# Second feed-forward projection as seven half-size products per tile, on eight cores

## The edit

A tile's second projection is a product of h (512 rows x 4096) and W (4096 x 1024). It is cut into 2 x 2 quarters: h by rows (256) and features (2048), W by features (2048) and columns (512). Instead of eight products of quarters it makes seven, of sums and differences of quarters, and adds each with its sign into one or two quarters of the result (Strassen's scheme). So:

- TensorE makes 7 products of 2 x 16 matmuls with 512 columns for each tile.
- VectorE makes five sums or differences of quarters of h for each tile (`cb`, 128 x 4096 bf16 each, two buffers), and 24 scaled additions of 128 x 512 from PSUM into `xr` where it had 4 of 128 x 1024.
- The seven weight factors are made once, in pass 1: for each pair of W_proj blocks VectorE adds five additions of 128 x 512 bf16 behind the two quantised blocks, and one store of 7 x 128 x 512 takes the place of two stores of 128 x 1024. `qo` is one buffer there.
- The seven factors don't stay in SBUF: they are 14 pieces of 128 x 4096 bf16 (1 MB), loaded for each tile anew into 8 buffers. The first 8 are loaded by SyncE, all others are begun by ScalarE, which waits for TensorE to have done with the buffer.
- PSUM of pass 2 is eight banks of 512; the order of loads of `xr`, stores of y and layer norms is changed to suit.

```diff
+PRODUCTS = [
+    (3, [(0, 1, 1), (1, 1, 1)]),
+    (4, [(0, 0, 1), (1, 0, 1)]),
+    (1, [(0, 1, 1), (0, 0, -1)]),
+    (2, [(0, 0, 1), (1, 1, 1)]),
+    (6, [(0, 0, 1)]),
+    (0, [(1, 0, 1), (1, 1, -1)]),
+    (5, [(1, 1, 1)]),
+]
+COMBOS = [((0, 0), (0, 1), 1), ((0, 0), (1, 1), 1), ((0, 1), (1, 1), -1), ((1, 0), (1, 1), 1),
+          ((1, 0), (0, 0), -1)]
...
-    WpjT = [sb2(f"WpjT{i}", [128, 8 * D], BF16) for i in range(4)]
+    piece = [sb2(f"piece{i}", [128, KH // 2 * 512], BF16) for i in range(NPC)]
+    cb = [sb2(f"cb{i}", [128, KH * 256], BF16) for i in range(2)]
...
+    def load_piece(e, q):
...
+            p, hf = (q - NPC) // 2, q % 2
+            if hf == 0:
+                e.wait_ge(p_pc, p + 1)
+            else:
+                e.wait_ge(p_h2, 2 * p + 2)
+        e.dma_start(out=piece[q % NPC][:], in_=wpq_d[PRODUCTS[q // 2 % NP][0], q % 2]
+                    ).then_inc(d_pc[q % NPC], 16)
...
+    def pe_product(e, t, p):
...
+        if p == 0:
+            e.wait_ge(a_g, NFC * t + KH)
...
+        if p == 1:
+            e.wait_ge(a_g, NFC * (t + 1))
+        if p >= 2:
+            e.wait_ge(v_cb, NCB * t + p - 1)
+        for hf in range(2):
+            q = 2 * g + hf
+            if g < NP * NT1 - 1:
+                e.wait_ge(d_pc[q % NPC], 16 * (q // NPC + 1))
...
+            for s in range(2):
+                if hf == 0 and p >= 4:
+                    e.wait_ge(v_r2, last_upd(t, p - 4, s))
+                elif hf == 0 and p < 2 and t > 0:
+                    e.wait_ge(v_r2, last_upd(t - 1, p + 4, s))
+                for k in range(8 * hf, 8 * hf + 8):
+                    mm = pe_term(e, t, p, s, k)
...
+    def pe_term(e, t, p, s, k):
+
+        if p < 2:
+            fc = k + KH * p
+            a = h_sb[:, fc * T1 + 256 * p + 128 * s:fc * T1 + 256 * p + 128 * s + 128]
+        else:
+            a = cb[p % 2][:, k * 256 + 128 * s:k * 256 + 128 * s + 128]
+        w = piece[(2 * (NP * t + p) + k // 8) % NPC]
+        return e.matmul(pM(p, s)[:], a, w[:, k % 8 * 512:k % 8 * 512 + 512],
+                        start=(k == 0), stop=(k == KH - 1))
...
@@ in dve_block, pass 1
+            if odd == 0:
+                e.wait_ge(d_qs[0], 16 * (16 + k))
+                e.wait_ge(d_qs[1], 16 * 16)
...
+            sums = ([(3, 1, 2, OP.add), (4, 8, 2, OP.subtract), (5, 0, 1, OP.subtract),
+                     (7, 0, 2, OP.add)] if odd else [(6, 1, 8, OP.add)])
+            for out, a, b, op in sums:
+                e.tensor_tensor(qo[:, out * 512:out * 512 + 512], qo[:, a * 512:a * 512 + 512],
+                                qo[:, b * 512:b * 512 + 512], op).then_inc(v_cq, 1)
...
@@ sp_jobs, pass 1
+            elif j % 2 == 1:
+                k = (j - 32) // 2
+                e.wait_ge(v_cq, NCB * (k + 1))
+                e.dma_start(out=wpq_d[:, k // (KH // 2), :, k % (KH // 2) * 512:
+                                      k % (KH // 2) * 512 + 512].transpose([1, 0, 2]),
+                            in_=qo[:, 512:8 * 512].rearrange("p (m x) -> p m x", x=512)
+                            ).then_inc(d_qs[0], 16)
...
+    def dve_combo(e, t, i):
...
+        if i >= 2:
+            e.wait_ge(p_h2, 2 * (NP * t + i) + 2)
...
+        e.tensor_tensor(cb[i % 2][:].rearrange("p (f i) -> p f i", i=256), quarter(*a), quarter(*b),
+                        OP.add if sign > 0 else OP.subtract).then_inc(v_cb, 1)
...
+    def dve_update(e, t, p, s):
...
+            e.scalar_tensor_tensor(xh, pM(p, s)[:], svm[:, 1:2] if sign > 0 else svm[:, 2:3], xh,
+                                   OP.mult, OP.add, accum_out=R2(col, gr) if last else None
+                                   ).then_inc(v_r2, 1)
...
@@ vector_prog, pass 2
+        for t in range(NT1):
+            for i in range(2):
+                dve_combo(e, t, i)
...
+            for p in range(NP):
...
+                for s in range(2):
+                    dve_update(e, t, p, s)
+                if p == 4:
+                    for s in range(2):
+                        dve_mean2(e, CPT * t + s)
+                if 2 <= p <= 4:
+                    dve_combo(e, t, p)
...
@@ scalar_prog, pass 2
+            for p in range(NP):
+                for hf in range(2):
+                    load_piece(e, 2 * (NP * t + p) + hf + NPC)
+                if p == 4:
+                    for s in range(2):
+                        act_square(e, CPT * t + s)
+                    for s in range(2):
+                        act_std(e, CPT * t + s)
```

More of the change, by code:

```diff
@@ L30 @@
 NRING = 3
+KH = NFC // 2
+NPC = 8
+PRODUCTS = [
[7 more added lines that the diff above has]
+]
+NP = len(PRODUCTS)
+NUPD = 2 * sum(len(u) for _, u in PRODUCTS)
+COMBOS = [((0, 0), (0, 1), 1), ((0, 0), (1, 1), 1), ((0, 1), (1, 1), -1), ((1, 0), (1, 1), 1),
+          ((1, 0), (0, 0), -1)]
+NCB = len(COMBOS)
 MAGIC = 12582912.0
@@ L154, in build_program @@
     wst = [sb1(f"wst{i}", [128, 1024], F32) for i in range(NRING)]
-    qo = [sb1(f"qo{i}", [128, 1024], BF16) for i in range(2)]
+    qo = sb1("qo", [128, 9 * 512], BF16)
+    loraN0 = sb1("loraN0", [128, D], BF16)
     loraW = sb1("loraW", [128, FF], BF16)
[L158 to L161, removed]
+    pad0 = sb1("pad0", [128, 480], BF16)
     q_sb = [q_e, sb1("q_sb1", [128, H * T1], BF16)]
@@ L266, in pass1_done, with quantised, upd_no, last_upd @@
             e.wait_ge(d_x1[i], 4 * NCH)
-        for i in range(2):
-            e.wait_ge(d_qs[i], 8 * NJ)
+        quantised(e)
+    def quantised(e):
+        e.wait_ge(d_qs[0], 8 * NJ)
+        e.wait_ge(d_qs[1], 4 * NJ)
+    def upd_no(t, p, s, u):
+        return (NUPD * t + 2 * sum(len(PRODUCTS[i][1]) for i in range(p))
+                + s * len(PRODUCTS[p][1]) + u + 1)
+    def last_upd(t, p, s):
+        return upd_no(t, p, s, len(PRODUCTS[p][1]) - 1)
+    def half_done(t, hi, col, s, p_end=NP):
+        found = [upd_no(t, p, s, u) for p in range(p_end)
+                 for u, (a, b, _) in enumerate(PRODUCTS[p][1]) if (a, b) == (hi, col)]
+        return found[-1] if found else 0
+    def row_done(gr):
+        t, ic = gr // CPT, gr % CPT
+        return max(half_done(t, ic // 2, col, ic % 2) for col in range(2))
     def sync_prog(e):
@@ L295, in sync_prog @@
                     e.wait_ge(v_ring, 2 * NJ + NB)
-                    for i in range(2):
-                        e.wait_ge(d_qs[i], 8 * NJ)
+                    quantised(e)
                     sp_x1T(e, 0)
                 if n == NSLOT:
-                    load_wpj(e, 0)
+                    for q in range(2):
+                        load_piece(e, q)
                 if c == NCH - 1 and s == 4:
                     e.wait_ge(p_o, NCH)
-                    load_wpj(e, 1)
+                    for q in range(2, 4):
+                        load_piece(e, q)
                 sp_jobs(e, n)
-        load_wpj(e, 2)
+        for q in range(4, 6):
+            load_piece(e, q)
         e.wait_ge(p_wo, 2 * NCH)
[L307 to L313, removed]
+        for q in range(6, NPC):
+            load_piece(e, q)
+        for t in range(NT1):
+            sp_x1T(e, t + 1)
+            if t + 1 < NT1:
+                for ic in range(CPT):
+                    load_xr(e, CPT * (t + 1) + ic)
         gr = NCH - 1
@@ L426, in gpsimd_prog @@
                     pool_xf(e, c // CPT + 2)
[L427 to L430, removed]
+                for t in range(2):
+                    if n == NSLOT - 34 + 8 * t:
+                        for i in range(4):
+                            e.wait_ge(d_x1[i], 16 * (t + 1))
+                        pool_xb(e, t)
                 if n == NSLOT - 12:
@@ L453, in gpsimd_prog @@
         pass1_done(e)
-        for gr in range(NCH):
-            if gr == 0:
+        for t in range(NT1):
+            if t == 0:
                 e.wait_ge(d_bp, 16)
[L457 to L462, removed]
+            elif t + 1 < NT1:
+                pool_xb(e, t + 1)
+            for gr in range(CPT * t, CPT * t + CPT):
+                e.wait_ge(d_yr[gr % 4], 16 * (gr // 4 + 1))
+                e.tensor_tensor(xr[gr % 4][:], xr[gr % 4][:], bpb[:], OP.add).then_inc(g_xb, 1)
+            for gr in range(CPT * t, CPT * t + CPT):
+                if gr < NCH - 1:
+                    store_y(e, gr)
     def pool_wo(e):
@@ L666, in tensor_prog @@
                 n = NFC * t + fc
-                if t == 1 and fc < 4:
-                    e.wait_ge(v_r2, fc // 2 + 1)
-                if n >= 4:
+                if t > 0 and fc < 4:
+                    e.wait_ge(v_r2, last_upd(t - 1, 3 if fc < 2 else 6, fc % 2))
+                elif n >= 4:
                     e.wait_ge(a_g, n - 3)
-                pe_h(e, n, pF(n))
-            if t == 0:
-                pe_y_first(e)
-                continue
[L675 to L685, removed]
-                    mm.then_inc(p_h2, 1)
+                pe_h(e, n, pF(n)[:])
@@ L888, in dve_last @@
[L888 to L903, removed]
+        if j >= 32:
```

(135 more changed lines are left out.)

129 lines of the change are left out of this document (61 added, 68 removed).

## The program it belongs to

```python
x = layernorm(x + attn(x))          # chunked linear attention, RMS norm, Wo
h = qat_lora_linear(x, W_fc, b_fc, A_fc, B_fc)         # 1024 -> 4096
h = gelu(h)
h = qat_lora_linear(h, W_proj, b_proj, A_proj, B_proj) # 4096 -> 1024
x = layernorm(x + h)

def qat_lora_linear(x, W, b, A, B):
    Wq = fake_quant_weight(W)       # round(W / scale) * scale, 8 bits, one scale per tensor
    return x @ Wq.T + b + 2 * (x @ A.T) @ B.T
```

## Where the time went without the edit

| | |
|---|---|
| median of the timed runs | 2884.59 us |
| fastest timed run | 2884.50 us |
| the profiled execution, by the same clock | 2872.23 us |
| span of its slowest core in the profile | 2870.7 us (other cores from 2853.1) |
| PE busy | 2810.8 us, 98% |
| DVE, ACT, POOL busy | 908.9, 933.0, 479.2 us |
| chain that ended last | PE 92%, DMA 5%, DVE 1% |
| granted TensorE clock, mean by core | 0.995 to 0.998 |
| DMA | 335.20 MB, mean 117 GB/s |

### One profiled run, no edit

One profiled execution on the slowest core, in us unless ns is written; L12 is line 12 of the kernel. 1 busy time (PEld: TensorE's weight loads), 2 busy tenths in 40 slices (PEclk: granted clock), 3 DMA queues, 4 the chain that ended last, 5 costly groups with the idle time before them and its releaser, 6 DMA issues.

```text
span 2870.7 us, 40929 instructions; the slowest of 8 cores (2853.1 to 2870.7 us)
## 1 busy us (share of the span) xinstructions
PE 2810.8 (98%) x14470; PEld 1326.4 (46%) x14470; DVE 908.9 (32%) x1820; ACT 933.0 (33%) x1587; POOL 479.2 (17%) x437
## 2 busy tenths in 40 slices
PE   6999999999999899999999999999999999999999
PEld 2454545445445454444444444444444444444444
DVE  2677876666666553100100100101101001001001
ACT  2333333333333246133233142232232242332331
POOL 1211212332332221200100101101101101101001
PEclk9999999999999999999999999999999999999999
DMA  9999989999988967511311312212113113113101
GB/s 181 193 228 225 239 192 193 206 199 210 192 199 211 180 185 217 140 52 44 89 42 47 88 30 59 74 42 62 59 37 81 59 30 88 49 40 89 45 30 45
DMA packets 299383, 335.20 MB, mean 117 GB/s; under 512 B 209760, under 2 KB 231520, under 8 KB 298624
## 3 DMA queue, kind: packets, MB, share of 16 engines
q1 hardware_dynamic: 255904, 218.03, 31.6%
q0 software_dynamic: 43136, 114.27, 16.9%
q10 hardware_dynamic: 144, 0.26, 0.0%
HBM read 237.58 MB, written 100.66 MB: 118 GB/s over the span
## 4 chain that ended last, share of the span: by engine, by line
PE 92%; DMA 5%; DVE 1%; issue 1%; SPq 0%; ACT 0%; POOL 0%; DVEq 0%; ACTq 0%; POOLq 0%
PE pF L696 29%; PE pP L682 29%; PE pR L547 12%; PE pR L552 7%; PE pR L605 7%; DMA o2f<-ap 2%; PE pR L696 2%; PE pF L716 1%; DMA WvT<-wvT 1%; PE pP L716 1%; PE pA L593 1%; PE pA L590 1%; PE pS L581 1%; PE pA L564 1%; DMA wpq<-qo 1%
## 5 line engine op out<-in xcount | busy, mean ns | idle before, releaser
L696 PE MATMUL pF<-x_fm,WfcT 128*128 128x512 bf16 x3856 | 834.9, 379 | 0.0
L682 PE MATMUL pP<-WpjT,h_sb 128*128 128x512 bf16 x3840 | 831.2, 379 | 0.0
L696 PEld LDWEIGHTS pF<-x_fm,WfcT 128*128 128x128 bf16 x3856 | 377.2, 98 | 455.1 <-issue 0.4
L682 PEld LDWEIGHTS pP<-WpjT,h_sb 128*128 128x128 bf16 x3840 | 375.7, 98 | 453.1
L998 ACT ACTIVATE h_sb<-pF,bfc_sb,svm 128x512 bf16<-128x512 f32 x482 | 372.5, 777 | 407.1 <-PE pF L696 406.7
L525 POOL DMA_DIRECT2D y<-xr x63 | 36.1, 573 | 1499.0 <-DVE xr L919 1499.0
L1053 ACT ACTIVATE junk<-xr 128x1024 bf16<-128x1024 f32 x63 | 66.5, 1055 | 607.5 <-DVE xr L879 607.5
L917 DVE RECIPROCAL rows<-rows 128x1 f32<-128x1 f32 x63 | 10.3, 164 | 799.2 <-ACT rows L1070 799.2
L547 PE MATMUL pR<-x_fm,WqT 128*128 128x512 bf16 x1024 | 237.1, 381 | 24.6 <-ACT WqT L1076 24.6
L879 DVE SCALAR_TENSOR_TENSOR xr<-pP,svm,xr 128x1024 f32<-128x1024 f32 x61 | 78.3, 1284 | 565.2 <-PE pP L682 565.2
L605 PE MATMUL pR<-WoT,o2f 128*128 128x512 bf16 x1024 | 243.5, 381 | 8.6 <-DMA o2f<-ap 8.6
(11 more groups left out here) (104 smaller groups left out, 1922.2 us busy)
## 6 DMA issues: line engine op xcount, KB each, us to landing
xr<-x SPq DMA_DIRECT2D x64, 512.0 KB, 7.1
wst<-wfcT SPq DMA_DIRECT2D x64, 512.0 KB, 6.7
x1s<-xr POOLq DMA_DIRECT2D x64, 512.0 KB, 7.0
wst<-wprojT SPq DMA_DIRECT2D x64, 512.0 KB, 5.8
xr<-x1s SPq DMA_DIRECT2D x64, 512.0 KB, 3.6
y<-xr POOLq DMA_DIRECT2D x63, 512.0 KB, 3.0
x1b<-x1s POOLq DMA_DIRECT2D x16, 1024.0 KB, 9.1
x_fm<-xT POOLq DMA_DIRECT2D x15, 1024.0 KB, 19.8
```

Of the source, the lines that this page charges most:

```text
L682: mm = e.matmul(pP[gr % 2][:, hf * 512:hf * 512 + 512], h_sb[:, fc * T1 + ic * 128:fc * T1 + ic * 128 + 128], WpjT[fc // 8][:, fc % 8 * D ...
L696: mm = e.matmul(ph, WfcT[fc // 8][:, dc * 1024 + fc % 8 * 128:dc * 1024 + fc % 8 * 128 + 128], x1_fm[:, dc * T1:(dc + 1) * T1], start=(dc ...
```

## Timing with the edit

Change in run time: -2.3%.

| | before | after |
|---|---|---|
| timed runs | 2882.34 to 2884.59 us | 2816.22 and 2818.91 us |
| ratio to before, 95% interval | | 0.977 (0.9742 to 0.9799) |
| span of the slowest core in the profile | 2870.7 us | 2817.4 us |
| mean span of the eight cores | 2862.4 us | 2800.8 us |
| range of the cores' spans | 2853.1 to 2870.7 us | 2780.2 to 2817.4 us |

All times in this document are of executions in which the cores kept their full clock; the others are longer whatever the kernel, and on the chip of the last two experiments cores 0 to 3 never kept it, so there cores 4 to 7 are compared.

The account below looks back on a forecast made before the run. TensorE was taken to bound pass 2, busy throughout at full clock. 2884.6 - 110.8 (fewer matmuls) + 6 (pass 1 and longer end) = 2780 us, with 2764 to 2808 us in 8 cases of 10.

Parts of the forecast that it names:

- 110.8 us fewer matmuls: Pass 2, second projection: 512 fewer matmuls in 16 tiles at 0.2165 us each, all on the path.
- 6 us lost: Pass 1 and the end: 4 us allowed for additions and larger store, 2 us for the longer end.
- 203 GB/s were forecast: Pass 2 DMA: 14 pieces, 14.7 MB a tile, with the 57 GB/s of before about 203 GB/s, held to be carried.
- The rival that I priced: Pass 2: pieces come only at 123 GB/s, 119 us a tile, adding some 245 us, about 3025 us; slower: 0.03.
- the combinations: Pass 2, VectorE: five of 4096 columns a tile, 4.87 us each at the pace of the 1024-column row.
- the 0.5 us a tile that they might have come late: Pass 2: a later combination may be 0.5 us late once a tile where updates pile up, 8 us in all.
- off TensorE's path mostly; I allow 4 us: Pass 1: five additions of 512 columns and a larger store by pair of blocks stay mostly off TensorE's path; 4 us allowed.
- the steady state for all 16 tiles: Pass 2: each tile makes 224 matmuls for 256, 512 fewer in 16 tiles, all on the path.
- The end: End of the kernel: 2 us allowed for it being longer.

Follow-up runs that it names:

- the last two experiments: Changed kernel with 1 KB rows written densely, then with 8 KB padding behind each factor; median span of cores 4 to 7 profiled: 2776.4 us and 2803.9 us.

## Review

### Why the forecast had the sign, and missed the size

The change takes 512 of 4096 matmuls out of the second projection. It was forecast at 2780 us (2764 to 2808), from 2884.6 us: 110.8 us fewer matmuls, 6 us lost. It came to 2816 to 2819 us, ratio 0.977.

**The main cause of the outcome: the matmuls left out give about 110 us, and some 50 us of it are lost again, in two places that each run once.** On the mean of the cores' spans: 2862.4 us before, 2800.8 us after. With only four of the seven factors stored it was 2770.4 us, so some 30 us are the factor store at the end of pass 1. With that and without the load and bias addition of the residual of tile 0 it was 2747.7 us, so some 23 us are the passage into pass 2. 2862.4 - 2747.7 = 114.7 us, against the 110.8 us of the sum. These runs were on different chips: the kernel before had a mean span of 2870.0 us (three runs) where the four factors were stored and 2862.6 us (five runs) where the load was left out too, so the split is good to some 8 us, and the second part may be 17 us.

**Right: each tile of pass 2.** A tile takes 55.25 us for h and 48.35 us for its seven products, 6.90 us less than before, without one wait in the 15 tiles behind the first.

**Right: the weight factors loaded anew for each tile.** From 1300 to 2700 us each core moved 204 to 207 GB/s with its DMA engines at 0.66 to 0.70 and no wait of TensorE; 203 GB/s were forecast. The rival that I priced, transfers at 123 GB/s and 3025 us, did not come.

**Too dear: the combinations.** A sum or difference of two quarters of h was priced at 4.87 us, scaled from a float32 row with one operand in PSUM; 128 x 4096 in bf16 took 2.28 us, and the 0.5 us a tile that they might have come late, which only widened the range, fell away. The Trainium skill, "VectorE: DVE Perf Modes", section "What auto-detection actually checks", states that the engine takes a double-rate mode where all tensors are 16 bits wide with step 1, and that tensor_tensor gets no further; the trace agrees, 2.13 times the pace of the float32 row.

**The step that failed: that the sums and the larger factor store in pass 1 stay "off TensorE's path mostly; I allow 4 us".** They cost some 30 us. I saw that VectorE was at 68% and the DMA engines at 0.88 there, gave the store no price of its own, and took the 0.88 for room. Between 720 and 1040 us TensorE's idle time rose from a mean of 1.6 to 25.6 us, its clock fell to 0.94 to 0.97, and the DMA share was 0.98 to 1.04. The wait that the profile names is that of VectorE for its one buffer, and this is not the cause: with the store made from a tile that nobody writes any more, so that nobody waited for it, TensorE lost as much (27.6 us idle), now waiting for the transposing transfers of attention. The five sums are not the cause either: with all of them made, and four of seven factors stored, idle time was 6.1 us.

**What makes the store of all seven factors dear is where its rows go.** The change writes 896 rows of 1 KB for a pair of blocks, scattered over the seven factors, 8 KB from one partition to the next. The same 896 KB as 128 rows of 7 KB, in one stretch, took the loss away: 2781.13 to 2793.4 us, idle time 8.9 us. The same 896 rows of 1 KB in one stretch did nearly as well: a median span of 2776.4 us on the four cores that can be compared, against 2805.3 us with the change. With 8 KB of padding between the factors, so that the distance is not exactly 2 MB, little changed: 2803.9 us, and never below 2789.2 us in six runs, on the chip where the dense rows never exceeded 2785.9 us. And the old stores of 256 KB, their rows 8 KB apart instead of adjacent, landed in 5.7 to 7.5 us instead of 3.0 to 3.6 us. Scattering alone is not enough, though: four of the seven factors, their rows just as scattered, landed 512 KB in 4.4 to 5.2 us and left the DMA share at 0.82 to 0.87, as it was before the change. Why scattered rows are slow in the one store and not in the other, no run shows. The Trainium skill, "DMA: Bandwidth & Descriptors", section "Latency and other measured facts", tells of copies in HBM that slow down when their rows lie a large power of two apart, and names padding by a few KiB or a contiguous layout as cures. Here the contiguous layout helped, and padding the large distance, which is the one between factors, did little; the 8 KB between partitions stayed in that run.

**The step that was missing: the first tile.** The forecast took the steady state for all 16 tiles. In tile 0 the residual can't be loaded until the last row of pass 1 is stored, as it goes into the same memory: that store landed 16.1 us after its issue, the load came 10.5 us behind it, GpSimd's additions of the bias followed, then VectorE's additions of the products, and only then, as it stands behind them in VectorE's program, the combination that TensorE needed. Before, TensorE's first result came 48 us after the start of the first projection, and the same chain was through by then. Now it comes with the first product, after 6.9 us, and VectorE then stood idle for 21.9 us until the residual was there. TensorE waited 9.8 to 18.2 us by core, 14.0 us on the mean. With the load and the bias of tile 0 left out and the factor store made small, it waited 0 to 1.7 us and kept its full clock; the small store alone had left 11.9 to 14.9 us. With the load alone left out, the bias still waited for and the factor store as large as ever, it waited 4.7 to 11.8 us and the time stayed at 2815 to 2823 us. How much of that rest is the bias and how much the late last store, no run shows.

**Each idle stretch cost more than itself.** Behind one wait for a store in pass 1, in which TensorE was idle for 4.1 us, 16 matmuls took 5.21 us that take 3.56 us elsewhere, at a granted clock of 0.68. Idle time rose by 36 us in the two places (24.0 + 12.4), and about 50 us were lost. The rest, some 13 us, goes for the most part with the clock: 0.94 to 0.98 in the two places, where it had been 0.98 to 1.00. By these clocks and TensorE's busy time there (294 and 244 us) it is an estimated 16 us.

**The end** grew by 2.7 us where 2 us were allowed: from the start of tile 1's first projection to the end of the kernel, 1664.4 us before and 1563.6 us after, is 100.8 us less, where 15 tiles of 6.90 us give 103.5.

### What to carry to other kernels

Where the DMA engines are near 0.9 busy, price an added transfer by the time that it takes them and not by its bytes: look at where its rows go, and at what else waits behind it. The wait that the profile names first, here for the buffer, can be the place where a full queue shows and not what fills it; take the wait away and see whether the time goes or moves. A steady state says nothing of the first tile: when a change shortens the work that used to cover a load, look at that load once more where the pipeline fills.

### What the runs showed of the hardware that was not expected

- A store of 896 rows of 1 KB took 8.5 to 9.8 us to land (medians of cores 4 to 7) with the rows scattered and 5.4 to 6.0 us in one stretch; in rows of 7 KB it was 5.4 to 6.9 us. On engines this full, the place of the rows counted, and their size hardly did. With four of the seven factors, 512 rows just as scattered, it was 4.4 to 5.2 us.
- The GB/s of that stage were 197 to 206 with the share at 0.98 to 1.04 and 206 to 220 with it at 0.88 to 0.95 in rows of 7 KB: the share tells how full the engines are, the GB/s don't.
- In pass 2 every core moved 204 to 207 GB/s for 1400 us without one wait of TensorE.
- Behind idle stretches of 4.1 and 7.9 us in pass 1, TensorE's next 5 to 7 us had a granted clock of 0.68 and 0.55.
